# Graph attention with a routed expert layer: the loop over attention tiles written out as straight-line code

**Profiler page.** How to read it: one execution, slowest core, us unless ns; L and a number is a source line. 1 busy time by engine, 2 the same in 40 slices (tenths; PEclk the granted TensorE clock), 3 DMA queues, 4 the chain that set the end, 5 groups by cost and what they waited for, 6 DMA issues and landing times. The chain is left out here.

```text
span 927.3 us, 26967 instructions
## 1 busy us (share of the span) xinstructions
PE 836.5 (90%) x8866; PEld 727.6 (78%) x8866; DVE 696.5 (75%) x1518; ACT 650.5 (70%) x1004; POOL 298.8 (32%) x681
## 2 busy tenths in 40 slices
PE   5799999979989997996997999976699999999993
PEld 4578888858867885885885888865699999999992
DVE  6888888858876885884886788863877878787860
ACT  5599898868877895894886888952456566656640
POOL 6111332522433423333252243232023323242423
PEclk9899999979998998997998999996899999999997
DMA  9920210220201202012022020063346565656412
GB/s 289 267 42 3 42 37 20 53 55 2 54 26 31 52 8 50 18 37 55 2 53 49 8 54 14 14 219 104 110 125 202 138 204 131 217 128 198 105 13 25
DMA packets 55866, 75.38 MB, mean 81 GB/s; under 512 B 5408, under 2 KB 48576, under 8 KB 55744
## 3 DMA queue, kind: packets, MB, share of 16 engines
q1 hardware_dynamic: 46016, 56.90, 19.4%
q0 software_dynamic: 9728, 16.86, 11.4%
HBM read 66.25 MB, written 16.92 MB: 90 GB/s over the span
## 5 line engine op out<-in xcount | busy, mean ns | idle before, releaser
L908 PE MATMUL ps<-ident,scores 128*128 128x128 f32 x2048 | 285.0, 283 | 33.3 <-issue 30.3
L908 PEld LDWEIGHTS ps<-ident,scores 128*128 128x128 f32 x2048 | 232.9, 144 | 88.0 <-issue 41.3
L500 ACT COPY probsT<-ps 128x512 f32<-128x512 f32 x384 | 212.7, 587 | 107.4 <-PE ps L908 107.4
L474 ACT ACTIVATE scores<-scores,row_min 128x2048 f32<-128x2048 f32 x127 | 256.0, 2016 | 1.6 <-DVE row_min L707 1.6
L685 DVE CUSTOM_DVE_ANT_0 scores<-ps,mask 128x1024 f32<-128x1024 f32 x128 | 156.6, 1223 | 56.6 <-PE ps L891 44.3
L707 DVE CUSTOM_DVE_ANT_0 scores<-ps,mask,row_min 128x1024 f32<-128x1024 f32 x128 | 164.3, 1283 | 26.7 <-DVE row_min L685 18.0
L891 PE MATMUL ps<-keysT,queriesT 96*128 96x512 f32 x512 | 156.2, 422 | 9.3 <-DVE row_min L707 5.1
L927 PE MATMUL ps<-probsT,values 128*32 128x128 f32 x4096 | 142.2, 281 | 0.8 <-DVE outT L829 0.8
L1294 POOL DMA_INDIRECT out<-y_sb,ids x48 | 74.1, 1543 | 172.1 <-DVE y_sb L1449 162.3
L927 PEld LDWEIGHTS ps<-probsT,values 128*32 128x32 f32 x4096 | 107.0, 112 | 23.1 <-issue 22.6
L1340 ACT ACTIVATE hid<-ps,b1T 128x320 f32<-128x320 f32 x128 | 67.7, 529 | 78.3 <-PE ps L1517 55.0
(11 more groups left out here) (201 smaller groups left out, 1087.1 us busy)
## 6 DMA issues: line engine op xcount, KB each, us to landing
w_raw<-in_L_ffn_W SPq DMA_DIRECT2D x32, 1024.0 KB, 7.3
mask<-in_adj POOLq DMA_DIRECT2D x16, 512.0 KB, 6.9
slots_x<-probsT SPq DMA_DIRECT2D x16, 260.0 KB, 5.1
x_in_sb<-slots_x SPq DMA_DIRECT2D x16, 260.0 KB, 2.7
scores<-in_L_gnn_x SPq DMA_DIRECT2D x4, 512.0 KB, 9.8
x_q<-in_x SPq DMA_DIRECT2D x16, 128.0 KB, 2.1
probsT<-in_x SPq DMA_DIRECT2D x1, 2048.0 KB, 16.7
values<-in_L_gnn_v SPq DMA_DIRECT2D x1, 2048.0 KB, 18.2
```

The lines of the kernel that those rows point to most:

```text
L474: nc.scalar.activation(buf, buf, ACT.Exp, bias=row_min[:, 1, g % 4:g % 4 + 1], scale=-1.0, accum_out=row_sum[:, bass.ds(t * H + g, 1)]).th ...
L500: nc.scalar.copy(probsT[:, g, BPG * grp:BPG * grp + BPG, :], t_ps[grp % 2][:, :].rearrange("p (c n) -> p c n", n=P)).then_inc(act_ev, 1)
L908: last = nc.tensor.transpose(t_ps[grp % 2][:, i * P:i * P + P], scores[:, h % SM, m:m + P], ident[:, :])
```

**Old kernel.**

| what | before |
|---|---|
| median of 3 runs | 924.94 us (924.32 to 926.84) |
| the profiled execution: its time | 929.26 us |
| its span, first to last instruction | 927.3 us |
| granted TensorE clock, mean | 0.950 |
| PE, PEld, DVE, ACT, POOL busy | 836.5, 727.6, 696.5, 650.5, 298.8 us |
| instructions in the profile | 26967 |
| instruction queues q8 and q14 | 76 and 46 packets, 1.25 and 0.38 MB |

**Computes.**

```python
def gnn(x1, x2, v, adj):                       # N 2048, 8 heads of 32
    q = x1.reshape(n, 8, -1).transpose(1, 0, 2) * SCALE
    k = x2.reshape(n, 8, -1).transpose(1, 0, 2)
    vv = v.reshape(n, 8, -1).transpose(1, 0, 2)
    scores = jnp.where(adj > 0, jnp.einsum('hnd,hmd->hnm', q, k), NEG_FILL)
    attn = jax.nn.softmax(scores, axis=-1)
    return jnp.einsum('hnm,hmd->hnd', attn, vv).transpose(1, 0, 2).reshape(n, -1)

def ffn(x, Wg, bg, W1, b1, W2, b2):            # 16 experts, 256 -> 1024 -> 256
    w, idx = jax.lax.top_k(x @ Wg + bg, 2)
    w = jax.nn.softmax(w, axis=1)
    combine = jnp.einsum('tk,tke->te', w, jax.nn.one_hot(idx, 16))
    for e in range(16):
        h = jax.nn.gelu(x @ W1[e] + b1[e], approximate=False)
        out = out + combine[:, e:e + 1] * (h @ W2[e] + b2[e])
    return out

x = x + gnn(layernorm(x), L0_gnn_x2, L0_gnn_v, adj)      # x is 2048 x 256
x = x + ffn(layernorm(x), Wg, bg, W1, b1, W2, b2)
```

**Change tried.** Each engine's program now holds all 16 tiles one after the other. The tile's number is a Python integer everywhere, so that all waits are on constants and all addresses are fixed, and no engine jumps back before the expert stage. The order of the work in a tile is the same.

```diff
-    def tiles(eng, step):
+    def tiles(step):
         step(FIRST, 0, 0)
-        step(MID, 1, 1)
-        step(MID, 2, 0)
-        with eng.Fori(3, NT - 2, 2) as it:
-            step(MID, it, 1)
-            step(MID, it + 1, 0)
+        for it in range(1, NT - 1):
+            step(MID, it, it % 2)
         step(LAST, NT - 1, 1)
...
-        tiles(sp, tile)
+        tiles(tile)
...
-        tiles(pool, tile)
+        tiles(tile)
...
-        tiles(act, tile)
+        tiles(tile)
...
-        tiles(dve, tile)
+        tiles(tile)
...
-        tiles(pe, tile)
+        tiles(tile)
```

**Estimate beforehand.** The prediction took TensorE to bound the kernel where the change acts. Removing five jumps back would save 46 us, between sums of 48 and 43, with constants adding at most a microsecond or two: 879 us, range 870 to 890.

**Effect.** The kernel now needs 5.0% less time.

| what | before | after |
|---|---|---|
| median | 925.49 us (924.32 to 926.84, 4 runs) | 879.18 us (877.29 to 879.64, 4 runs) |
| the profiled execution: time, span | 929.26, 927.3 us | 878.83, 876.9 us |
| PE busy, granted clock | 836.5 us, 0.950 | 820.5 us, 0.972 |

The ratio is 0.9495 (95% interval 0.9475 to 0.9515): 46.3 us less. The busy times of VectorE, ScalarE and GpSimd are within 1.3 us of what they were, and TensorE's is 16 us less, mostly as fewer matmuls run at 1.2 GHz.

The account below looks back on a forecast made before the run.

Parts of the forecast that it names:

- TensorE bounds attention: First tiles' straight code and inside a loop turn: TensorE is busy for the whole 20 us of a window, at clock 1.00.
- the expert stage would not change: After attention: the expert stage follows it and stays, so all of the change lies on the path that sets the end.
- the clock falls behind the hole: After each jump back: next matmuls run at the 1.2 GHz level; a window holds 133 matmuls where its neighbour holds 272.
- The strongest way to slower: Straight code fetched from memory: one 4.8 us wait in each of 12 tiles, 58 us against 46, 937 us; slower 0.03.
- full windows up to 193 us: Early tiles: code up to 193 us is straight and its windows are full, put against the case of fetch waits.
- constants in place of registers: All engines' waits and addresses: registers cost nothing TensorE waits for; constants give at most a microsecond or two.
- two sums: Five loop turns of 75.8 us: 9.6 us over 66.2 gives 48 us; against 67.2 gives 43 us; 46 us taken.
- the lower sum: Five loop turns against tile 15's 33.6 us a tile: 5 x (75.8 - 67.2) = 43 us.
- all other engines stop with TensorE: At the five jumps back: every other engine stops while TensorE stands still, 4.80 us at once in one of them.

**Why the prediction was right, and where a term of it was off.**

**What the loss is.** The main cause is TensorE's wait for its own instructions after each jump back to the loop's head, and the low clock behind it. From tile 1 to tile 15 the kernel before took 511.0 us and the kernel after 461.6; 44.6 of the 49.4 us are five jumps of 8.9 us, and 4.7 are the use of registers in place of constants, below. With the jump back in TensorE's program alone, the four others straight, the kernel took 921.1 us; with TensorE alone straight 888.9. With one jump in place of five it took 890.6. That the wait is for instructions, fetched block by block, two things show. With 64 more instructions ahead of the loop, so that its head lay further on, the second of the two holes behind each jump, 1.9 to 2.1 us long in the kernel before, vanished, and a jump's tile took 38.4 us in place of 42.4; a wait for another engine's buffer, or a fixed price of a jump, would have stayed. And TensorE's instruction queue moved 76 packets of 16 KB before and 63 after, and 67 with one jump, so 2 to 4 more for a jump; with one jump, one of them was moved in the first hole and the next began less than half a microsecond after it, ahead of the second.

The Trainium skill, "Runtime: NRT & Kernel Launch", section on instruction fetch mechanics, says that an engine's program comes in 16 KB blocks fetched ahead in sequence, and that a taken branch to a block outside the current window stops the engine until the block is there. The packets' size (1.25 MB / 76), the packets moved in the holes and the hole that went when the head was moved agree with it; the length of the holes is this trace's.

**Where TensorE stands and what it costs.** The prediction held that TensorE bounds attention, that a hole in it goes whole into the end, and that the expert stage would not change. All three held: tiles in straight code have TensorE (PE) busy 33.01 of 33.02 us, and from the end of attention to the end of the kernel it is 303.9 us before and 304.3 after.

**The clock.** The prediction said that the clock falls behind the hole, and had its cost inside the time of a whole turn without a price of its own. The runs show the fall and size it. The granted clock is 0.50 in the 1.9 us behind the second hole, and with one jump left the holes sum to 6.3 us and the work at 1.2 GHz (32 value products in 1.94 us against 1.08, 8 transposes in 1.70 against 1.09, and the 8 transposes before) adds about 2. The clock is thus about a quarter of what that jump costs.

**Straight code is fetched in time.** The strongest way to slower was that the long program would wait for its fetch in each tile. It did not: the profile lists no wait of TensorE from 100 to 550 us, and each tile takes 33.02 us within 0.01, while its queue brings a packet every 9 to 10 us. The prediction argued this from full windows up to 193 us, which it called straight code. That was a slip: the loop's program begins with tile 3, behind tile 2's mark at 128 us. The loop's first turn is still code without a jump, so that the argument held.

**The registers, under-sized.** The prediction gave constants in place of registers at most a microsecond or two, as TensorE waits for nothing of the kind. They gave 4.7 us: 0.43 us in each tile. The reasoning looked for the cost on TensorE, and there it is nothing (33.01 us a tile with only TensorE looped). Most of it lies on VectorE, which TensorE awaits at one place in each tile: the row minimum of head 7, where 12 waits of 0.3 us make 3.7 us in the trace before. With VectorE alone in the loop a plain tile took 33.34 us, against 33.02; the other 0.1 us was not taken apart. The clue was in the trace before, in a wait line too short to be noticed at 0.3 us, but there 12 times, once for each tile of the loop.

**The size, 46 us.** The prediction took 46 us between two sums, each from five turns of the loop, 75.8 us a turn. Against two tiles of 33.1 us a turn loses 9.6 us, 48 in all; against two of 33.6 it loses 8.6, 43 in all. The 33.1 came from tiles 2 to 4, ahead of the first jump; tile 2 is straight code, and tiles 3 and 4 are the loop's first turn. It was the better ruler: the straight tile is 33.02, by which five turns lose 48.8 of the 49.4 us of the two traces. The 33.6 was measured from VectorE's register step in tile 14 to the reciprocal in tile 15. The step comes 0.9 us ahead of its own reciprocal, and from mark to mark that tile is 32.7 us, so that the lower sum rests on a wrong length of a tile. Both sums compare a turn with registers to tiles that hold little of their cost (by the marks tiles 2, 3 and 4 take 32.87, 32.94 and 33.45 us), which puts the registers' cost under the jumps' name. By the medians the gain is 46.3 us, of which the registers are 4.7 and five jumps about 41.6, or 8.3 each (an estimate, 46.3 - 4.7): the jumps were somewhat over-sized and the registers under-sized. That the medians differ by 46.3 and not by the 50.4 of the two spans comes from the profiled execution of before, which took 929.26 us against a median of 925.49; the time of a jump's tile differs from one to the next (41.75 to 43.74 us in that execution). The near agreement of 879 with 879.18 is thus partly luck.

**The others' jumps.** The prediction saw all other engines stop with TensorE, which looked like part of the loss. In the kernel before VectorE comes back 2.0 us late. With TensorE's jumps gone and theirs kept, they cost 1.2 us each. With TensorE's kept and theirs gone a jump costs 8.7 us, and with both 8.9, so that theirs are nearly hidden.

**What to carry to other kernels.**

When the bound engine shows idle time put down to issue at equal distances, look for the jump of a hardware loop there, and price it by the time of a turn against straight iterations of the same program, not by the hole alone: here the 6.3 us of holes at one jump cost 8.2 in all. Writing the loop out removes it where the program may grow; where it may not, fewer and longer turns do (one jump in place of five gave 34 of the 46 us). Another place of the loop's head took 4.0 us from each jump by the traces, but the 64 instructions that moved it cost 12.5 us, so that this run gained only 4 us in all. Write out the program of the engine that bounds first: TensorE's alone gave 35 of the 46 us.

**What the runs showed of the hardware that was not expected.**

- A jump's price depends on where its target lies: 8.9 us, and 4.9 with the head 64 instructions further on. Only these two places were tried.
- 64 semaphore increments in a row on TensorE cost 12.5 us, of which the timeline shows 9.57 us as one hole; the profile does not say how much is the increments and how much the fetch or the program behind them, and no run parted them:

```profile
129.75 1.39 PE L896 MATMUL ps<-keysT,queriesT 96*128 96x512 f32 x4
140.72 1.97 PE L913 MATMUL ps<-ident,scores 128*128 128x128 f32 x8 [9.57 <-issue]
```

- What makes a tile with a jump vary between 41.75 and 43.74 us in one run is open. The first holes are 3.4 to 3.7 us at three of the five jumps before and 4.8 and 4.9 at the other two; with the other four engines straight all five are 3.4 to 3.8. That their fetches lengthen TensorE's is thus suggested by one trace of each, and not shown. Nor was it tried whether the data that moves in the same microseconds does (the next mask, 512 KB, takes 6.9 us from issue to landing in the profile before).
